# A depthwise convolution as diagonal matmuls, or as four taps stacked on the rows of one matmul

**Profile.** How to read it: one execution, slowest core, us unless ns; L and a number is a source line. 1 busy time by engine, 2 the same in 40 slices (tenths; PEclk the granted TensorE clock), 3 DMA queues, 4 the chain that set the end, 5 groups by cost and what they waited for, 6 DMA issues and landing times.

```text
span 2056.4 us, 40950 instructions; the slowest of 8 cores (2046.5 to 2056.4 us)
## 1 busy us (share of the span) xinstructions
PE 1982.2 (96%) x16264; PEld 983.8 (48%) x16512; DVE 923.4 (45%) x823; ACT 590.5 (29%) x870; POOL 154.0 (7%) x292
## 2 busy tenths in 40 slices
PE   4999999999999999999999999999999999999998
PEld 2454445555555555555544444444444444444443
DVE  5753102677777777777784220022200222025555
ACT  3562213444444444444432121121211211100000
POOL 0113100000000000000000220022100111000000
PEclk9999999999999999999999999999999999999999
DMA  7989400011111111111133992177631554248994
GB/s 197 200 187 149 77 26 16 16 36 57 36 37 38 40 40 36 37 40 38 42 73 66 141 145 41 51 116 112 89 87 36 77 77 66 76 131 235 273 265 117
DMA packets 94779, 186.37 MB, mean 91 GB/s; under 512 B 11650, under 2 KB 38530, under 8 KB 92546
## 3 DMA queue, kind: packets, MB, share of 16 engines
q0 software_dynamic: 41472, 75.52, 25.4%
q1 hardware_dynamic: 37188, 79.89, 13.1%
q10 hardware_dynamic: 15936, 28.32, 4.0%
HBM read 214.09 MB, written 45.09 MB: 126 GB/s over the span
## 4 chain that ended last, share of the span: by engine, by line
PE 93%; DMA 3%; issue 2%; ACT 1%; DVE 1%; SPq 0%; DVEq 0%; ACTq 0%; POOLq 0%
PE ps_g L564 31%; PE ps_g L553 21%; PE ps_g L660 16%; PE ps_y L600 6%; PE ps_g L737 5%; PE ps_y L737 5%; PE ps_y L645 2%; PE ps_y L638 2%; PE ps_t L580 2%; PE ps_y L594 2%; DMA xin<-x 1%; PE ps_y L609 1%; DMA wsl<-wur 1%; DMA wsl<-wgr 1%; DVE bst L1008 0%
## 5 line engine op out<-in xcount | busy, mean ns | idle before, releaser
L564 PE MATMUL ps_g<-xnt,wsl 128*128 128x512 bf16 x3001 | 673.2, 383 | 18.4 <-DMA wsl<-wur 2.9
L564 PEld LDWEIGHTS ps_g<-xnt,wsl 128*128 128x128 bf16 x3072 | 301.2, 99 | 380.7 <-issue 32.3
L553 PE MATMUL ps_g<-xnt,wsl 128*128 128x512 bf16 x1923 | 451.9, 380 | 13.9 <-issue 6.2
L972 DVE SCALAR_TENSOR_TENSOR hid<-ps_g,pack_sb,gat 128x512 bf16<-128x512 f32 x184 | 138.1, 751 | 618.8 <-PE ps_g L564 618.7
L942 DVE TENSOR_TENSOR tsb<-ps_t,pbf_sb 128x2048 bf16<-128x2048 f32 x128 | 293.1, 2289 | 212.9 <-PE ps_t L580 211.2
L660 PE MATMUL ps_g<-wd,hid 128*128 128x512 bf16 x1442 | 319.1, 379 | 3.9 <-DVE hid L972 2.4
L553 PEld LDWEIGHTS ps_g<-xnt,wsl 128*128 128x128 bf16 x2048 | 189.6, 98 | 203.2 <-issue 9.7
L769 ACT ACTIVATE gat<-ps_g,pack_sb 128x512 bf16<-128x512 f32 x192 | 131.4, 687 | 473.3 <-PE ps_g L564 473.3
L660 PEld LDWEIGHTS ps_g<-wd,hid 128*128 128x128 bf16 x1472 | 143.9, 98 | 176.5 <-issue 3.3
L600 PEld LDWEIGHTS ps_y<-diag,x1h 128*128 128x128 bf16 x2048 | 126.0, 98 | 23.5 <-issue 0.7
L600 PE MATMUL ps_y<-diag,x1h 128*128 128x128 bf16 x2048 | 136.1, 220 | 0.0
(11 more groups left out here) (69 smaller groups left out, 1162.2 us busy)
## 6 DMA issues: line engine op xcount, KB each, us to landing
wsl<-wgr POOLq DMA_DIRECT2D x96, 256.0 KB, 4.2
wsl<-wur POOLq DMA_DIRECT2D x96, 256.0 KB, 4.0
xin<-x SPq DMA_DIRECT2D x32, 512.0 KB, 9.7
xg_dr<-yt SPq DMA_DIRECT2D x16, 1024.0 KB, 4.1
wd<-wdt POOLq DMA_DIRECT2D x48, 256.0 KB, 6.5
xnt<-xg_dr SPq DMA_DIRECT2D x12, 1024.0 KB, 11.7
hid<-x SPq DMA_DIRECT2D x68, 128.0 KB, 5.3
out<-hid ACTq DMA_DIRECT2D x68, 128.0 KB, 4.7
```

The lines of the kernel that those rows point to most:

```text
L553: ins = e.matmul(ps[:, :], w[:, 128 * k:128 * (k + 1)], xnt[:, TOK * k + 512 * p:TOK * k + 512 * (p + 1)], start=(k == 0), stop=(k == NK - 1))
L564: ins = e.matmul(ps[:, :], w[:, 128 * k:128 * (k + 1)], xnt[:, lo:lo + 512], start=(k == 0), stop=(k == NK - 1))
L972: e.scalar_tensor_tensor(hid_of(nb, mh)[:, 512 * p:512 * (p + 1)], ps_g[no[key] % 2][:, :], cns[:, 2:3], gat[:, lo:lo + 512], ALU.mult, AL ...
```

**Old kernel.**

| what | value |
|---|---|
| time, median of 3 runs | 2054.82 us |
| time of the profiled execution | 2057.89 us |
| its span on the slowest core | 2056.4 us |
| TensorE matmul busy | 1982.2 us, 96% of the span |
| VectorE busy | 923.4 us, 45% |
| ScalarE busy | 590.5 us, 29% |
| chain that ended last: TensorE | 93% |
| chain: DMA | 3% |
| chain: issue | 2% |

**Task.**

```python
xn = layernorm(x)                                   # x: [16, 2048, 1024]
xp = xn @ in_proj_w.T + in_proj_b                   # 1024 -> 2 * 2048
x1, x2 = split(xp, 2, axis=-1)
u = conv1d(x1, conv_w, taps=4, causal, one filter per channel) + conv_b
u = silu(u)                                         # 2048 channels
h = dA * h + dB * u_t                               # 16 states a channel, a scan over 2048 steps
y = sum(C * h)
s = (y * silu(x2)) @ out_proj_w.T + out_proj_b
ffn = (silu(xn @ wg.T) * (xn @ wu.T)) @ wd.T        # hidden size 3072, int32 weights / 127
out = x + s * silu(ffn)
```

**Patch.** The convolution's input is taken to DRAM and read back four times, one tap shifted per 32 partitions: a column of `x1r` holds 32 channels by 4 taps. A matmul with weights of 128x32 (`stk`, the taps of 32 channels) gives 32 channels by 512 tokens; four of them fill the four strips of 32 partitions of a bank. The result has channels on the partitions, so ScalarE applies bias and silu into `v_sb`, TensorE transposes it in four blocks, and ScalarE copies it to `u_sb`. `vm` has one buffer instead of two, and VectorE's order of work in the steps is shifted accordingly. The first four `x` blocks are loaded after only the small `pack` and beside the first slab; the other slabs wait for them. The inverse deviations are computed for two blocks at a time among the first eight. The first four down-weight tiles are no longer loaded between early slabs but with the rest.

```diff
-            for w in range(12):
-                load_slab(w)
-            for k in range(4):
-                load_wd(k)
-                load_slab(12 + k)
-            for w in range(16, 30):
+            load_slab(0)
+            e.wait_ge(x_in[3], 16)
+            for w in range(1, 30):
                 load_slab(w)
             e.wait_ge(xn_done, NQ)
             e.wait_ge(ring_done, use["xn", NQ - 1] + 1)
-            for k in range(4, 20):
+            for k in range(NH):
                 load_wd(k)
-                load_slab(26 + k)
-            for k in range(20, NH):
-                load_wd(k)
+                if k % 3 < 2:
+                    load_slab(30 + k - k // 3)
...
+            def load_x1r(i, k):
+                n = 8 * i + k
+                e.wait_ge(x1_out[i % 2], 16 * (i // 2 + 1))
+                if n >= NRP:
+                    e.wait_ge(ring_done, use[("conv",) + divmod(n - NRP, 8)] + 1)
+                lo = 2048 * (n % NRP)
+                for tap in range(4):
+                    t0 = XH * (k // 4) + 512 * (k % 4) + 1 + tap
+                    e.dma_start(out=x1r[32 * tap:32 * tap + 32, lo:lo + 2048].rearrange("p (g t) -> p g t", g=4),
+                                in_=x1_dr[i, :, t0:t0 + 512].rearrange("(g d) t -> d g t", g=4)).then_inc(x1r_in[n % NRP], 16)
...
             def conv(i, k):
                 ps = ring_free(("conv", i, k))
+                n = 8 * i + k
+                e.wait_ge(x1r_in[n % NRP], 64 * (n // NRP + 1))
...
-                e.matmul(ps.rearrange("p (c d) -> p c d", c=4), bfs["ones"], bias, start=True, stop=False,
-                         skip_group_check=True)
+                for g in range(4):
+                    s0 = 128 * (i % 2) + 32 * g
+                    r0 = 2048 * (n % NRP) + 512 * g
+                    ins = e.matmul(ps[32 * g:32 * g + 32, :], stk[:, s0:s0 + 32], x1r[:, r0:r0 + 512],
+                                   start=True, stop=True)
+                ins.then_inc(ring_done, 1)
+
+            def u_transpose(i, k):
+                ps = ring_free(("ut", i, k)).bitcast(BF16)
+                e.wait_ge(ring_act, rtaken["conv", i, k])
                 for c in range(4):
-                    for tap in range(4):
-                        lo = XH * b + 128 * (c0 + c) + 1 + tap
-                        dg = 512 * (i % 2) + 128 * tap
-                        ins = e.matmul(ps[:, 128 * c:128 * (c + 1)], x1_of(i)[:, lo:lo + 128],
-                                       diag[:, dg:dg + 128], start=False, stop=(tap == 3), skip_group_check=True)
+                    lo = 512 * (k % 2) + 128 * c
+                    ins = e.transpose(ps[:, 128 * c:128 * (c + 1)], v_sb[:, lo:lo + 128], idm)
                 ins.then_inc(ring_done, 1)
...
                         if more and st < 4:
                             conv(i + 1, 2 * st + k)
+                            if k == 1:
+                                u_transpose(i + 1, 2 * st)
...
+                    if more and st < 4:
+                        u_transpose(i + 1, 2 * st + 1)
                     outputs(i, st)
...
+            def conv_silu(i, k):
+                e.wait_ge(ring_done, use["conv", i, k] + 1)
+                n = 8 * i + k
+                if n >= 2:
+                    e.wait_ge(ring_done, use[("ut",) + divmod(n - 2, 8)] + 1)
+                e.activation(v_sb[:, 512 * (k % 2):512 * (k % 2 + 1)], bank(("conv", i, k)), AF.Silu,
+                             bias=packed["cbs"][:, i:i + 1]).then_inc(ring_act, 1)
+
             def u_evac(i, k):
-                e.wait_ge(ring_done, use["conv", i, k] + 1)
+                e.wait_ge(ring_done, use["ut", i, k] + 1)
                 to = u_sb[:, TOK * (i % 2):TOK * (i % 2 + 1)].rearrange("p (d c) -> p d c", c=NC)[:, :, 4 * k:4 * k + 4]
-                e.activation(to, bank(("conv", i, k)).rearrange("p (c d) -> p d c", c=4), AF.Silu).then_inc(ring_act, 1)
+                ps = bank(("ut", i, k)).bitcast(BF16)[:, 0:512]
+                e.activation(to, ps.rearrange("p (c d) -> p d c", c=4), AF.Identity).then_inc(ring_act, 1)
...
-            rstd(0)
-            for q in range(4):
-                xn_evac(q)
-            rstd(1)
+            rstd(0, 2)
+            rstd(2, 2)
+            xn_evac(0)
+            xn_evac(1)
+            rstd(4, 2)
+            xn_evac(2)
+            xn_evac(3)
+            rstd(6, 2)
...
                         toep_evac(*next_toep(i, st))
                     if st == 0 and i >= 1:
                         y_transpose(i - 1)
-                    if st == 1 and i >= 1:
+                    if st == 1:
+                        make_vm(i, 1)
+                    if st == 2 and i >= 1:
                         gating(i - 1)
                     if more:
-                        if st == 2:
+                        if st == 3:
                             make_f(i + 1)
                             make_w(i + 1)
-                        if st == 3:
+                        if st == 4:
                             make_vm(i + 1, 0)
-                        if st == 4:
-                            make_vm(i + 1, 1)
+                        if st == 5:
                             make_d0(i + 1)
```

More of the change, by code:

```diff
@@ L42 @@
 NGI = 6
-PACK = (("b1s", 32), ("convws", 64), ("cns", 8), ("ktab", NE))
+NRP = 5
+PACK = (("b1s", 32), ("wst", 64), ("cbs", 16), ("cns", 8), ("ktab", NE))
 PARM = (("al1", 256), ("ld1", 256), ("b1p", 256), ("c1p", 256))
-PBF = (("idbs", 128), ("tmask", 128), ("ones", 128))
+PBF = (("idbs", 128), ("tmask", 128), ("sel", 32))
 XH = 4 + S
@@ L115, in ring_order @@
         yield ("conv", 0, k)
+        if k >= 1:
+            yield ("ut", 0, k - 1)
         if k == 5:
@@ L118, in ring_order @@
             yield ("wt", 0, 1)
+    yield ("ut", 0, 7)
     for k in range(2):
@@ L126, in ring_order @@
                     yield ("conv", i + 1, 2 * st + 1)
+                    yield ("ut", i + 1, 2 * st)
+                    yield ("ut", i + 1, 2 * st + 1)
                 elif st == 5:
@@ L241, in build_nc @@
         u_sb = sbuf(ea, "u_sb", [128, 2 * TOK], BF16)
-        vm = sbuf(ea, "vm", [128, 2 * 4096], BF16)
+        x1r = sbuf(ea, "x1r", [128, NRP * 2048], BF16)
+        v_sb = sbuf(ea, "v_sb", [128, 2 * 512], BF16)
+        vm = sbuf(ea, "vm", [128, 4096], BF16)
         y_sb = sbuf(ea, "y_sb", [128, 2 * TOK], BF16)
@@ L292, in build_nc @@
         d0_done = sem("d0_done")
-        diag_done = sem("diag_done")
+        stk_done = sem("stk_done")
+        x1_out = [sem("x1_out%d" % k) for k in range(2)]
+        x1r_in = [sem("x1r_in%d" % k) for k in range(NRP)]
         toep_done = sem("toep_done")
@@ L369, in last_of_slab, with rstd_no @@
             return no[key + (1,)]
+        def rstd_no(q):
+            return q // 2 + 1 if q < 8 else q // 4 + 3
         def next_toep(i, st):
@@ L391, in load_e @@
                             in_=e_dr[:, 16 * NE * i:16 * NE * (i + 1)]).then_inc(e_in[i % 2], 16)
+            e.dma_start(out=pack[:], in_=pack_dr[:, :]).then_inc(pack_in, 16)
             for q in range(4):
                 load_x(q)
-            e.dma_start(out=pack[:], in_=pack_dr[:, :]).then_inc(pack_in, 16)
-            e.dma_start(out=pbf[:], in_=pbf_dr[:, :]).then_inc(pack_in, 16)
+            e.dma_start(out=pbf[:], in_=pbf_dr[:, :]).then_inc(pbf_in, 16)
             for q in range(4, 8):
@@ L399, in sync_program @@
             e.dma_start(out=parm[:], in_=parm_dr[:, :]).then_inc(parm_in, 16)
-            for r in (0, 32):
-                e.dma_start(out=cbf[r:r + 1, :], in_=cbrow[0:1, :]).then_inc(cbf_in, 16)
             for q in range(8, NQ):
@@ L406, in sync_program @@
             load_e(1)
+            def load_x1r(i, k):
[8 more added lines that the diff above has]
+                                in_=x1_dr[i, :, t0:t0 + 512].rearrange("(g d) t -> d g t", g=4)).then_inc(x1r_in[n % NRP], 16)
+            e.wait_ge(gemm_done, no["f2", 0, 7, 1] + 1)
+            for k in range(8):
+                load_x1r(0, k)
+            for k in range(NRP):
+                load_x1r(1, k)
             for i in range(NI):
-                if 1 <= i < NI - 1:
+                if i + 1 < NI:
+                    for k in range(NRP, 8):
+                        load_x1r(i + 1, k)
+                if i + 2 < NI:
                     e.wait_ge(w_done, i + 1)
                     e.wait_ge(vm_done, 2 * (i + 1))
-                    e.wait_ge(d0_done, i + 1)
-                    load_e(i + 1)
+                    load_e(i + 2)
                 if i >= 1:
@@ L415, in sync_program @@
                     e.dma_start(out=xg_dr[i - 1], in_=yt[:]).then_inc(xg_out, 16)
+                if i + 2 < NI:
+                    for k in range(NRP):
+                        load_x1r(i + 2, k)
             e.wait_ge(gate_done, NI)
@@ L682, in tensor_program @@
                     down(0, tt, half)
+            for p in range(4):
+                in_proj(("x1", 1, p))
             for k in range(8):
```

(65 more changed lines are left out.)

71 lines of the change are left out of this document (26 added, 45 removed).

**After the run.** Run time went up by 1.8%.

The changed kernel took 2090.2 us (median of 4 runs, 2084.9 to 2100.9). Against the kernel before, the ratio is 1.018 with a 95% interval of 1.0112 to 1.0249: slower by 1.1 to 2.5%. I had forecast 1998 us. Some executions of every kernel fall into a slower state of the chip, so the times here are medians of the other runs, and a ratio, which compares these with the kernel before in the same sitting, can differ from the quotient of two medians by some 0.3%.

A forecast was written before the change was run, and what follows sets the result against it. The prediction took TensorE to bound the steady stretch, at 47.2 us a tile. Gains of 50 us over 16 tiles and 6 us at the start, off 2055, gave about 1998 us, 8 in 10 between 1972 and 2022.

The forecast's parts named there:

- The step that failed: Steady tiles: reloads of about 5 MB a tile at 226 GB/s take 23 us inside 43, hidden.
- the gain of a tile: Steady tiles: net 2.1 to 3.5 us saved per tile, times 16 giving 34 to 56 us.
- A saving of 3.1 to 4.0 us a tile: TensorE, steady tiles: old convolution's 8.7 us replaced by 4.7 to 5.6 us.
- 1 us of waiting: First four steps of a tile: next convolution waits for ScalarE's second pass, 0.3 us each, 1 us a tile.
- the 50 us taken as most likely: All 16 tiles: most likely net gain, within 34 to 56 us.
- 74 to 102 ns for 512 columns: New convolution on TensorE: cost of one narrow matmul, making 2.4 to 3.3 us a tile.
- 71 ns each: New convolution on TensorE: cost of one transpose by the chain, making 2.3 us a tile.
- the give-back where the DMA queues are full: At 180 to 200 us: moved down-weights return and cost 3 us, leaving the start a net 6 us.
- The strongest way to a slower kernel that I named: Convolution: narrow matmuls not overlapping cost 215 ns, 6.9 us; a tile loses 1.5 us, about 2073 us; slower given 0.04.

The follow-up runs named there:

- The start's half alone: Kernel before plus only inputs loaded ahead of the slabs, inverse deviations by pairs and four early down-weights moved back: 2050.9 us against 2056.7, ratio 0.9974.

**Why the prediction was wrong.**

**The main cause.** The convolution's input now goes out to DRAM and comes back four times, 4.2 MB a tile, and with rows 8208 bytes apart those reads are too slow for the time that a tile has. With the rows laid 8448 bytes apart and the blocks at multiples of 1 KB, and bytes, pieces and waits unchanged, the kernel took 2018.5 us instead of 2090.2, a gain of 2.0% over the kernel before instead of a loss of 1.8%. With three quarters of the reloads left out it took 2027.5 us. Why reads from rows 8208 bytes apart are slow, the distance itself or the starts that it makes, stays open.

**The step that failed** was "the reloads move about 5 MB a tile; at the 226 GB/s of the start that is 23 us inside 43, hidden". The 226 GB/s were the rate of the first 26 us, in which input blocks in rows of 4 KB and slabs are loaded. The reloads read pieces of 1 KB from rows 8208 bytes apart, and a full run of 32 of them (4.19 MB, without the write) was issued from 404.64 to 432.66 us, 28.0 us, 150 GB/s; the 14 such runs took 27.0 to 37.2 us. With rows of 8448 bytes a run of 32 took 20.7 to 24.1 us, and about 5 us of it were waits for a free buffer, of which the changed kernel shows none. That leaves about 17 us, an estimate, for 4.19 MB, some 250 GB/s: for rows that lie well the price was about right. The issue rows of SyncE (start, length, what, count) of the changed kernel:

```profile
319.25 65.53 SPq L427 DMA_DIRECT2D x1r<-x_dr  x64
...
404.64 28.02 SPq L427 DMA_DIRECT2D x1r<-x_dr  x32
```

and with rows of 8448 bytes:

```profile
319.67 49.00 SPq L427 DMA_DIRECT2D x1r<-x_dr  x64
...
391.58 21.25 SPq L427 DMA_DIRECT2D x1r<-x_dr  x32
```

The step was wrong in its form too. It compared 23 us with a whole tile, as if the reloads could use all of it. They can start only when the write has landed (8.2 to 9.4 us) and have to land before the last convolution piece (some 8 us), and only behind that piece stands the last `x1` piece of the next tile, with which the circle begins again. So with 28 us of issuing the circle is about 45 us long, and longer with the slower runs. A tile took 47.0 us in the stretch from 441 to 583 us and 48.2 us over 13 tiles, against 47.2 before the change. But the circle's length was not the cause by itself: with reloads that needn't wait for the write the kernel took 2090.0 us, a ratio of 1.0164. There TensorE mostly stood still without a semaphore to wait for, and went on 1.1 to 1.6 us after a packet of instructions had landed.

**A term that the sum left out: the first convolution.** I multiplied the gain of a tile by 16. The first convolution has no earlier tile to load behind: from the end of the first down projection on, 64 reloads were issued in 65.5 us, and the stretch from the first down projection to the first Toeplitz block grew from 107.5 to 130.8 us. These 23 us are the larger part of the loss on the slowest core; on the eight cores the first Toeplitz block began between 353.3 and 372.5 us. With rows of 8448 bytes that stretch took 113.8 us (236.3 to 350.1), so 17 of the 23 us are the slow reads as well, and about 6 us stay with the round trip itself.

**A slip in the sum.** A saving of 3.1 to 4.0 us a tile less 1 us of waiting is 2.1 to 3.0 us, not 2.1 to 3.5, so 34 to 48 us over 16 tiles; the 50 us taken as most likely lay above that.

**What was right.** The narrow matmuls run beside each other: I had put 74 to 102 ns for 512 columns; the chain of waits of the changed kernel (start, length, what, count) has 0.33 us for four of them in the row below and 0.40 in others, 83 to 100 ns each, and 0.33 us for four transposes, 83 ns, where I had put 71 ns each.

```profile
477.39 0.33 PE ps_y L622 x4
477.73 0.33 PE ps_y L631 x4
```

With rows of 8448 bytes the wait for ScalarE's second pass came to 0.8 us a tile against my 1 us, and the net gain of a tile was there once the reloads came on time: 47.2 to 44.4 us, 2.8 us. Over all the tiles that made 38 us (897.4 to 859.2 from the first Toeplitz block to the second down projection). So with well-placed rows the time, 2018.5 us, lies inside my range, though 20 us above the 1998: the tiles gave 38 us and not 50, and the first convolution lost 6. The start's half alone gave about 5 us (2050.9 us against 2056.7) where I had put 6, with the give-back where the DMA queues are full: from 180 to 200 us TensorE worked 17.3 us instead of 19.9.

**The other side.** The strongest way to a slower kernel that I named, narrow matmuls that no longer overlap, at 215 ns each and 2073 us in all, gives a time close to the measured one by a mechanism that is not there. The kernel that goes through memory had a rival in the memory itself, and I gave it no price.

**What to carry to other kernels.**

When a change saves work on the engine that sets the end by sending data through DRAM and back, price the transfers in their own form: bytes over the rate of the nearest transfer with the same piece size and the same distance between rows, plus the write and the landing at either end, and the first use, which nothing hides. Try the pitch (the distance between rows) of an intermediate tensor in DRAM before giving such a change up: here 240 bytes of padding a row, with the blocks' starts moved to multiples of 1 KB, were worth some 70 us. In that run the windows lay one and five tokens early; padded rows with the right windows were not run. And when waits without a cause ("issue") grow to several us on the busiest engine, look at when its instruction packets land and what else the DMA engines carry then.

**What the runs showed of the hardware.**

- Where the rows lie in DRAM sets the speed of reads in 1 KB pieces. Rows 8448 bytes apart: 2016 to 2019 us; 8192: 2046 us; 8208, where most rows also start at no multiple of 256 bytes: 2090 to 2096 us. The Trainium skill, "DMA: Bandwidth & Descriptors", section "Latency and other measured facts", tells of copies that slow down when rows lie large powers of two apart, 2 MiB and more, and of padding that restores them. The runs here agree in kind, at 8 KB: padding from 8192 to 8448 bytes gave 30 us, while 8208 bytes, 16 more than 8192, were worse than 8192. That page of the Trainium skill has no row for pitches this small, and it tells of 192 bytes of padding that didn't help (at a pitch of 4 MiB), where 256 bytes did here.
- Beside slow reads other transfers are slow too: the store of the outputs, 1 MB each, landed in 4.1 us before the change (the page's median), 8.6 us beside the slow reloads and 4.4 us beside the same reloads from rows of 8448 bytes.
- TensorE's instructions come by DMA: the profile after lists a queue of 131 instruction packets (2.15 MB) beside those of the data. With reloads that didn't wait for the write and were issued almost without a break, TensorE stood still for up to 9.1 us at a time without a semaphore to wait for, and its work came back 1.1 to 1.6 us after the next packet of that queue had landed, in all twelve such gaps on two cores.
- Four narrow matmuls of 128x32 weights and 512 columns, on the four column strips in turn, take 0.33 to 0.40 us together at a granted clock of 1.00, or 83 to 100 ns each, against 215 ns for a full one of 512 columns (58.4% of 47.2 us over 128 in the kernel before).
